# Moving one small power ahead of a gather, some VectorE steps, and a TensorE register load

**Profile.** One profiled execution on the slowest core, in us unless ns is written; L12 is line 12 of the kernel. 1 busy time (PEld: TensorE's weight loads), 2 busy tenths in 40 slices (PEclk: granted clock), 3 DMA queues, 4 the chain that ended last, 5 costly groups with the idle time before them and its releaser, 6 DMA issues.

```text
span 47.6 us, 1022 instructions
## 1 busy us (share of the span) xinstructions
PE 38.4 (81%) x277; PEld 31.9 (67%) x277; DVE 36.0 (76%) x183; ACT 20.9 (44%) x58; POOL 26.1 (55%) x43
## 2 busy tenths in 40 slices
PE   1999769899999498999999999999999984435000
PEld 1998559899975285989985997998889740101000
DVE  2329996557999998999999868379897999975000
ACT  0073033533110349636789766333454968740000
POOL 4997400377798487830643620366060869798700
PEclk9999999999999999999999999999999999985555
DMA  0379950003458899960000002103300030302330
GB/s 0 77 160 372 401 198 7 0 7 110 121 157 256 343 363 389 384 201 3 0 0 0 0 0 71 53 0 117 110 0 7 0 110 0 110 28 83 110 110 0
DMA packets 2837, 5.31 MB, mean 111 GB/s; under 512 B 592, under 2 KB 848, under 8 KB 2832
## 3 DMA queue, kind: packets, MB, share of 16 engines
q1 hardware_dynamic: 1584, 2.50, 14.7%
q0 software_dynamic: 672, 1.84, 12.5%
q10 hardware_dynamic: 576, 0.92, 5.4%
HBM read 2.36 MB, written 1.05 MB: 72 GB/s over the span
## 4 chain that ended last, share of the span: by engine, by line
PE 53%; DMA 12%; DVE 8%; issue 6%; POOL 6%; ACT 5%; ACTq 3%; POOLq 3%
PE ps_h L958 25%; PE ps_y L968 18%; DMA w_nat<-in_L_ffn_weight 12%; POOL out L282 4%; PE ps_xt L926 4%; DVE xs L474 3%; PE ps_o L999 3%; POOLq L66 3%; ACTq L321 2%; ACT w_abs L357 2%; POOL r L277 1%; ACT z L335 1%; ACT z_square L342 1%; DVE res L522 1%; PE ps_qt L987 1%
## 5 line engine op out<-in xcount | busy, mean ns | idle before, releaser
L282 POOL DMA_INDIRECT out<-res,token_of x7 | 7.1, 1018 | 5.8 <-DVE res L522 5.6
L265 POOL DMA_INDIRECT xs<-in_x,token_of x7 | 7.0, 1000 | 5.1 <-DVE token_of L634 3.5
L331 ACT ACTIVATE silu<-ps_h 128x256 f32<-128x256 f32 x14 | 5.3, 382 | 7.1 <-PE ps_h L958 6.9
L958 PE MATMUL ps_h<-xn_t,tile_w 128*128 128x128 f32 x56 | 7.7, 280 | 0.7 <-issue 0.7
L958 PE MATMUL ps_h<-xn_t,ctx_t 128*128 128x128 f32 (+1 forms) x56 | 7.6, 283 | 0.3 <-ACT xn_t L327 0.2
L958 PEld LDWEIGHTS ps_h<-xn_t,ctx_t 128*128 128x128 f32 x56 | 6.9, 191 | 1.1 <-issue 1.0
L958 PEld LDWEIGHTS ps_h<-xn_t,tile_w 128*128 128x128 f32 x56 | 6.8, 192 | 1.1 <-issue 1.1
L968 PE MATMUL ps_y<-tile_w,gu 128*128 128x256 f32 x28 | 7.3, 383 | 0.0
L277 POOL TENSOR_TENSOR r<-square_sum,minus_half 128x1 f32<-128x1 f32 x8 | 4.8, 600 | 4.0 <-ACT z_square L342 3.8
L462 DVE TENSOR_TENSOR gu<-ps_h,silu 128x256 f32<-128x256 f32 x14 | 5.9, 420 | 1.4 <-ACT silu L331 1.3
L968 PE MATMUL ps_y<-ctx_t,gu 128*128 128x256 f32 x28 | 6.8, 383 | 0.0
(11 more groups left out here) (115 smaller groups left out, 59.4 us busy)
## 6 DMA issues: line engine op xcount, KB each, us to landing
tile_w<-ctx_t SPq DMA_DIRECT2D x7, 256.0 KB, 3.8
ctx_t<-in_ctx ACTq DMA_DIRECT2D x2, 256.0 KB, 5.3
ctx_t<-in_ctx SPq DMA_DIRECT2D x2, 256.0 KB, 5.0
w_nat<-in_L_ffn_weight ACTq DMA_DIRECT2D x1, 256.0 KB, 5.7
xs<-in_x ACTq DMA_DIRECT2D x1, 128.0 KB, 2.6
out<-res SPq DMA_DIRECT2D x1, 128.0 KB, 1.9
xs<-in_x,token_of POOLq DMA_INDIRECT x7, 3.4
out<-res,token_of POOLq DMA_INDIRECT x7, 2.5
```

The costliest lines, as they stand in the source:

```text
L265: G.indirect_dma_start(out=xs[:, t, :], out_offset=None, in_=x_rows, in_offset=bass.IndirectOffsetOnAxis(ap=token_of[:, t - 1:t], axis=0), ...
L282: G.indirect_dma_start(out=out_rows, out_offset=bass.IndirectOffsetOnAxis(ap=token_of[:, t - 1:t], axis=0), in_=res[:, t, :], in_offset=No ...
L331: A.activation(silu[:, i, :], ps_h[i % 2][:, 0:F], ACT.Silu).then_inc(silu_ready, 1)
L958: last = M(ps_h[i % 2][:, f * P:(f + 1) * P], w[:, k * F + f * P:k * F + (f + 1) * P], rows[:, k * P:(k + 1) * P], start=(k == 0), stop=(k ...
```

**Timings so far.**

| what | before |
| --- | --- |
| median of 3 runs | 49.3 us (49.27 to 49.76) |
| the profiled execution, its time | 49.34 us |
| its span | 47.6 us |
| TensorE busy | 38.4 us, 81% |
| VectorE busy | 36.0 us, 76% |
| ScalarE busy | 20.9 us, 44% |
| GpSimd busy | 26.1 us, 55% |
| mean granted TensorE clock | 0.947 of full speed |
| chain that ended last, TensorE's share | 53% |

**Computes.**

```python
def _L0_xattn_ref(hidden_states, token_ids, Wg, Wu, Wd):
    ...
    expert_ids = jnp.minimum(tid // tokens_per_expert, E - 1)
    out = jnp.zeros_like(hidden_states)
    for e in range(E):
        g = jax.nn.silu(jnp.einsum('bsd,fd->bsf', hidden_states, Wg[e]))
        u = jnp.einsum('bsd,fd->bsf', hidden_states, Wu[e])
        y = jnp.einsum('bsf,df->bsd', g * u, Wd[e])
        out = jnp.where((expert_ids == e)[..., None], y, out)
    return out

def _L0_ffn_ref(x, weight):
    ...
    alpha = jnp.maximum(jnp.mean(jnp.abs(weight)), EPS)
    w_q = ste_quantize(weight, alpha, -1.0, 1.0)
    beta = jnp.maximum(jnp.max(jnp.abs(x), axis=-1, keepdims=True) / 127.0, EPS)
    x_q = ste_quantize(x, beta, -127.0, 127.0)
    y = jnp.einsum('bsi,oi->bso', x_q, w_q)
    return y * alpha * beta
x = x + _L0_xattn_ref(_layernorm(x, axis=-1), itok_BxS_13_99985, ctx_2048, ctx_2048, ctx_2048)
x = x + _L0_ffn_ref(_layernorm(x, axis=-1), L0_ffn_weight)
```

**Change tried.** On GpSimd the power of tile 1 goes ahead of the fourth gather. On VectorE `add_y(1)` goes ahead of the statistics of tile 1, `variance1(1)` ahead of `gate(3)`, `normalize1(1)` ahead of `moments1(2)`, and `mask_boundaries` behind `normalize1(1)`. On TensorE `load_tiles` goes from ahead of `turn_xn(1)` to behind `expert_in(4)`.

```diff
@@ GpSimd
             gather(1)
             gather(2)
             gather(3)
+            rstd1(1)
             gather(4)
-            rstd1(1)
             gather(5)
             rstd1(2, 3)
             gather(6)
@@ VectorE
             scale_alpha()
             add_y(0)
             gate(2)
+            add_y(1)
             stats1(1)
             moments1(1)
+            variance1(1)
             gate(3)
-            variance1(1)
-            add_y(1)
             inverse_mean_w()
-            mask_boundaries()
             stats1(2)
             add_y(2)
+            normalize1(1)
+            mask_boundaries()
             moments1(2)
-            normalize1(1)
             stats1(3)
             moments1(3)
             variance1(2, 3)
@@ TensorE
             expert_out(1)
             expert_out(2)
             expert_out(3)
-            load_tiles()
             turn_xn(1)
             expert_in(4)
+            load_tiles()
             turn_xn(2)
             turn_xn(3)
             expert_in(5)
```

**Effect.** New time over old: 1.043, so slower.

| what | before | after |
| --- | --- | --- |
| median of all runs | 49.34 us (49.27 to 50.08, 6 runs) | 52.94 us (51.45 to 53.58, 6 runs) |
| ratio to before | | 1.043 (1.0357 to 1.0503) |
| the profiled execution, its time | 49.34 us | 51.62 us |
| its span | 47.6 us | 49.9 us |
| TensorE, VectorE busy | 38.4, 36.0 us | 38.5, 35.6 us |

The ratio is made of the executions whose clock was undisturbed (51.45 and 51.62 us after), which is why it is smaller than the ratio of the medians: in four of the six executions after, TensorE's mean granted clock was 0.907 to 0.935 instead of 0.96. The kernel became 4.3% slower, 2.1 us. The work is the same; it is the idle time that grew.

What follows compares the result with a forecast made beforehand. The prediction took the kernel to be bound by a relay: VectorE normalizes a sorted tile, TensorE turns and multiplies it. It summed 49.3 + 2.0 - about 0.2 absorbed = 51.1 us, range 50.2 to 51.9.

Steps and rivals of the forecast that it cites:

- VectorE stands still some 0.8 us at `add_y(1)`; the variance is out near 14.75 us: VectorE, tile 1: `add_y(1)` waits some 0.8 us for the second `expert_out`; variance near 14.75 us, not 13.77.
- The turn of tile 1 comes 0.5 us late: TensorE: tile 1 is normalized near 15.75 us instead of 15.23, so its turn is 0.5 us late.
- The fourth gather near 15.5 us, the next power near 17.9: GpSimd: fourth gather waits for tile 1's power, starting near 15.5 us, not 13.12; next power near 17.9, not 16.46.
- The rows land 3.4 us after the issue: Fourth gather: its rows land 3.4 us after issue, so they arrive near 18.9 us.
- `stats1(4)` holds the normalization of tile 2 beyond what the power does: VectorE: `stats1(4)` waits for rows, so `normalize1(2)` starts near 19.3 us instead of 17.21; the power alone holds to 18.6.
- The turn of tile 2 comes 2.0 us late, and about 0.2 us is absorbed behind it: TensorE: turn of tile 2 near 19.7 us, before at 17.74; adds 2.0 us, less about 0.2 absorbed at small gaps.
- the strongest rival: TensorE has hidden slack, tile 2 catches up and gathers land sooner than 3.4 us: 49.4 us; within 1% had 5%.
- The register load gives nothing back: TensorE: the register load moves out of a gap of at most 0.2 us and gives nothing back.

**Why the prediction was close, and where it missed.**

The prediction was 51.1 us (50.2 to 51.9), slower. Measured: a ratio of 1.043 (1.0357 to 1.0503), from executions of 51.45 and 51.62 us, against 49.34. The median of all six, 52.94 us, lies above the range: the other four, at lower clocks, took 52.80 to 53.58 us.

**The main cause.** Two waits were put in front of steps on which others depended. `add_y(1)`, ahead of the statistics of tile 1, waited 0.94 us for a product of TensorE; the power of tile 1, ahead of the fourth gather, made GpSimd wait 2.23 us for those statistics. The fourth gather started at 15.44 us instead of 13.12, and VectorE, whose fixed order has the statistics of its rows ahead of the normalization of tile 2, stood idle for 1.86 us until they landed. TensorE turned tile 2 11.28 us behind the first gather instead of 8.62. With GpSimd's order alone the kernel took 2.35% more (1.7% to 3.0%), with VectorE's alone 1.92% (1.5% to 2.4%), and with `add_y(1)` alone put back in the changed kernel it took 50.24 and 50.34 us.

The Trainium skill, "Trainium Architecture — The Big Picture", Inside one NeuronCore, says that each engine runs its own instruction stream and that engines meet only at semaphores; the trace agrees: nothing else went on GpSimd in those 2.23 us, though the fourth gather needed only indices that had been there by 8.75 us, when the first one started.

Point by point:

- *VectorE stands still some 0.8 us at `add_y(1)`; the variance is out near 14.75 us.* It stood 0.94 us, and the variance was out at 14.59 us in an execution whose first gather was 0.37 us earlier: 0.2 us later than forecast, counted from the first gather.
- *The turn of tile 1 comes 0.5 us late.* It came at 16.08 instead of 15.67 us, and counted from the first gather 0.8 us late.
- *The fourth gather near 15.5 us, the next power near 17.9.* 15.44 and 17.71 us; counted from the first gather the fourth one started 0.3 us later than forecast.
- *The rows land 3.4 us after the issue.* This term was mis-sized. It is the median of seven gathers, which before took 2.9 to 3.9 us. The fourth one took 3.77 us in the changed kernel and 4.0 with GpSimd's order alone. At its old place it took 3.57 us at most in the kernel before (13.12 to 16.69), and 3.7 in the kernel with only the register load moved.
- *`stats1(4)` holds the normalization of tile 2 beyond what the power does.* Shown: with the statistics of tile 4 moved behind the normalizations of tiles 2 and 3, the turn came 1.03 us sooner behind the first gather, and the power ended VectorE's wait. The time fell by some 0.3 us only, which is not clear of the noise: in the profiled executions 0.26 us went to later waits, and 0.37 to a later start, whose cause is open.
- *The turn of tile 2 comes 2.0 us late, and about 0.2 us is absorbed behind it.* Here the sum missed: the turn was 2.66 us late counted from the first gather (2.29 on the clock of each trace), and nothing was absorbed: from the turn to the end it was 29.87 us, and 29.86 before. Of the 0.7 us that the turn was later than forecast, the start of the fourth gather has 0.3 and its landing 0.4. The profiled time came out 0.5 us above the forecast and not 0.9, as the first gather of that execution came 0.37 us sooner than in the profile before; no step of the prediction has that, and it is luck. That TensorE had slack, the strongest rival, is refuted by the 29.87 us.
- *The register load gives nothing back.* Alone, it made a ratio of 1.0012 (0.9968 to 1.0057).
- The prediction said nothing of TensorE's clock. With 0.94 us of the 1.9 us of idle time filled with small products the ratio was 1.046 (1.041 to 1.051), so the clock is no part of the 4.3%; but the median of all runs, 52.94 us, has it in.

Why did the gather take longer to land than 3.4 us? That stays open. While it is under way, the seven copies of 256 KB for the expert weights are too. The mean busy share of the DMA engines between its start and its landing was 0.93 in the changed kernel, for 3.77 us, and 0.97 with GpSimd's order alone, for 4.0 us; in the kernel before it was 0.80, for 3.57 us at most. But some 3.7 us came at a share of 0.81 as well, both at the old place with only the register load moved and at the new place with the idle stretch filled. So the traffic may have a part in it, but these traces don't show that the later start made the gather slower. The Trainium skill, "DMA: Bandwidth & Descriptors", Queues, rings and completion order, says that a DMA engine takes turns between the queues it has work for, a packet at a time; no run here shows these turns.

**What to carry to other kernels.**

On an engine with a fixed order, a step put earlier brings its wait along: before moving it ahead of a step that is ready, such as a gather whose indices are there, compare when its operand comes with when the engine gets to it, and look up what stands behind the displaced step on the engine that consumes it. Where the trace shows the next engine with hardly a gap behind that place, as here, count such a delay in full. Delays that two engines bring may add: try each alone. Size a transfer by the landing of that very transfer where the trace shows it, and give it the spread of its kind (here 2.9 to 3.9 us), not the median alone.

**What the runs showed of the hardware.**

TensorE's granted clock can fall after an idle stretch of less than 2 us. The profiled execution with GpSimd's order alone had 1.77 us of idle time before the turn at 19.40 us. Its stretches (first column the stretch, third from the last TensorE's granted clock):

```profile
18.00:19.00 1.00, 0.00 (x0) 0.00 (x0) 0.40 (x2) 0.05 (x1) 0.81 (x1) 1.00 0.90 244
...
20.00:21.00 1.00, 0.81 (x5) 0.68 (x4) 1.00 (x7) 1.00 (x3) 0.17 (x1) 0.57 0.97 344
21.00:22.00 1.00, 1.00 (x7) 1.00 (x7) 0.69 (x4) 0.13 (x1) 0.75 (x1) 0.50 0.37 127
22.00:23.00 1.00, 1.00 (x4) 0.86 (x4) 0.16 (x1) 0.57 (x2) 0.00 (x0) 0.50 0.00 0
23.00:24.00 1.00, 1.00 (x6) 0.75 (x5) 1.00 (x4) 0.21 (x2) 0.00 (x0) 0.73 0.00 0
```

From about 20 to past 23 us the clock was at 0.50, the lower of its two levels, 1.2 GHz. It fell at about 20.1 us, some 0.7 us after TensorE had begun to work again. That execution took 52.54 us, against 50.38 to 50.85 in those with a mean granted clock of 0.947 to 0.962. The profiled execution after the whole change had 1.88 us of idle time and kept 1.00, so such a stretch does not always bring it on. Mean granted clocks of 0.935 or less came in four of six executions of the whole change (1.88 us idle before the turn of tile 2), two of six with GpSimd's order alone (1.77; a third was at 0.937 and took 52.51 us) and two of four with `add_y(1)` back (1.27); in none of four with the statistics of tile 4 moved (0.84), of four with VectorE's order alone (0.17), and of six with the stretch partly filled (1.05 left). But one of eight with the register load alone, which has no such gap there, was at 0.928, and the kernel before had executions down to 0.936 that were not longer (49.34 us). A mean does not tell where the clock fell; only the profile above does. So the counts point to the idle stretch without proving it the cause, still less the only one. The Trainium skill, "TensorE: Matmul & The Clock Gate", What's actually happening, says that the clock is gated down by default and activity releases it; the fall after an idle stretch agrees.
